# Nine steps of the first local attention set between the last steps of the linear attention

## The edit

The linear attention no longer opens a block; its programs become the first phase of the layers' block. Steps 0 to 8 of the first local attention are issued behind its steps 35 to 38 and 40 to 44. The PSUM banks of the later phases are renumbered, so that each bank is free when the local attention takes it, and the local attention's tiles are ordered so that they reuse memory of the linear attention. The four scalings of the rotation tables, which were issued together at step 36, are issued one each at steps 32 to 35. GpSimd's `modulate` has lag 14 for 13. The preload of ScalarE's table in the first local attention goes, and one memset of the MLP's `mT` covers its last chunk alone and is issued at step 10.

```diff
 class Phase:
-    def __init__(self, stages, first, n, between=None, begin=None):
+    def __init__(self, stages, first, n, between=None, begin=None, longer=None, more=0):
...
-            if 0 <= s - lag < self.n:
+            if 0 <= s - lag < self.n + (self.more if f is self.longer else 0):
                 f(self.first + s - lag)
...
-                unrolled([(keys, 0), (modulate, 13), (distances, 0)], 0, between={16: lambda: prepare_next.gpsimd(gp)})
+        return Phase([(keys, 0), (modulate, 14), (distances, 0)], 0, TILES, begin=begin,
+                     between={16: lambda: given.gpsimd(gp)})
...
-                between[36] = lambda: prepare_next.vector(dve)
+        for k in range(4):
+            between[TILES + k] = lambda k=k: given.vector(dve, k)
...
+    last = TILES - 1
+    left = {0: (v_q, last), 1: (a_rr, last), 2: (a_s, last), 3: (v_prod, last), 4: (v_base, last), 5: (v_base, last),
+            6: (v_og, last), 7: (v_res[1], last)}
+    return (sync, gpsimd, vector, scalar, tensor), left
...
-    BANKS = ((0, 1, 2, 3, 4, 5, 6, 7), (0, 1, 2, 6, 7, 5, 4, 3))
+    BANKS = ((2, 3, 5, 0, 4, 6, 1, 7), (2, 3, 5, 1, 7, 6, 4, 0))
...
-                         begin=lambda: nc.scalar.preload_act_table_set("natural_log_exp_and_others"))
+                         begin=(lambda: nc.scalar.preload_act_table_set("natural_log_exp_and_others")) if l else None)
...
-    BANKS = ((0, 1, 2), (5, 4, 7), 6, 3), ((0, 1, 2), (5, 7, 3), 4, 6)
+    BANKS = ((2, 3, 5), (6, 4, 7), 1, 0), ((2, 3, 5), (6, 7, 0), 4, 1)
...
-        nc.gpsimd.memset(mT[...], 1.0)
+        nc.gpsimd.memset(mT[:, :, LAST, :], 1.0)
...
-    ATT, MLP = TILES + 5, GROUPS + 4
+    LINEAR, ATT, MLP = TILES + 14, TILES + 5, GROUPS + 4
+    MERGED = {35: 0, 36: 1, 37: 2, 38: 3, 40: 4, 41: 5, 42: 6, 43: 7, 44: 8}
...
+    for s in range(LINEAR):
+        timetable.append((0, s))
+        if s in MERGED:
+            timetable.append((1, MERGED[s]))
     for l in range(DEPTH):
-        a, m = 2 * l, 2 * l + 1
-        begun = 2 if l else 0
+        a, m = 2 * l + 1, 2 * l + 2
+        begun = 2 if l else len(MERGED)
         steps = [(a, s) for s in range(begun, ATT)]
...
-                linear_attention(c, y, given.first_loads, given)
                 layers_in_one_block(c, y, given, layers, conv)
```

More of the change, by code:

```diff
@@ L201, in linear_attention @@
     MAX_STEP, MAX_SIG_LOG = 20.0, 41.0
-    with ExitStack() as ctx:
-        sb = c.sb(ctx)
+    with ExitStack() as own:
+        sb = c.sb(own)
+        ring = lambda name, n, *shape: sb("la_" + name, [P, n, *shape])
+        eps, heads = sb("la_eps", [P, 1]), sb("la_heads", [P, GH])
+        yst, ymv = ring("yst", 2, 6), sb("la_ymv", [P, TILES, 2])
+        lyv, ys, yb = (sb("la_" + n, [P, TILES]) for n in ("lyv", "ys", "yb"))
+        lms, rr = ring("lms", 2, GROUP * GH), ring("rr", 2, GROUP * GH)
+        ogT, sq = ring("ogT", 6, P), ring("sq", 3, P)
+        wog = sb("la_wog", [P, B, GH, E])
+        qe, attn = ring("qe", 3, Q_SLOTS, P), ring("attn", 3, GH, P)
+        sg, vk = ring("sg", 4, 2, P), ring("vk", 4, 2, P)
+        state = [sb(f"la_state{b}", [P, P]) for b in range(B)]
+        masks = sb("la_masks", [P, NLEV, P], U32)
+        keep = sb("la_keep", [P, P])
+        dist, dec = ring("dist", 2, 1 + SLOTS * P), ring("dec", 2, SLOTS, P)
         cT, ex4, sig4, silu = (sb(n, [P, 4]) for n in ("cT", "c_exp", "c_sigmoid", "c_silu"))
@@ L217, in linear_attention @@
-        ones, heads = sb("la_ones", [P, P]), sb("la_heads", [P, GH])
-        state = [sb(f"la_state{b}", [P, P]) for b in range(B)]
-        ring = lambda name, n, *shape: sb("la_" + name, [P, n, *shape])
+        ones = sb("la_ones", [P, P])
         rows, hT = ring("rows", 3, P), ring("hT", 3, P)
         u, ex = ring("u", 2, 3 * P), ring("ex", 2, 3 * P)
-        sg = ring("sg", 4, 2, P)
-        dist, dec = ring("dist", 2, 1 + SLOTS * P), ring("dec", 2, SLOTS, P)
         key, kend = ring("key", 2, P), ring("kend", 2, P)
-        vk = ring("vk", 4, 2, P)
@@ L226, in linear_attention @@
[L226 to L258, removed]
@@ new lines, in linear_attention, with in_turn @@
+    sem = lambda name: c.sem(ctx, "la_" + name)
+    signal = lambda name, every=1: Signal(sem(name), every=every)
+    def in_turn(name, n, every=1):
+        s = sem(name)
+        return [Signal(s, k, n, every) for k in range(n)]
+    c_in, w_in = sem("c_in"), sem("w_in")
+    x_in = [sem(f"x_in{k}") for k in range(TILES // CHUNK)]
+    g_set, v_set, a_set, p_set = sem("g_set"), sem("v_set"), sem("a_set"), sem("p_set")
+    v_xst, v_xb = in_turn("v_xst_xb", 2, CHUNK)
+    a_lx, a_xs = in_turn("a_log_xs", 2, CHUNK)
@@ new lines, in linear_attention @@
+    a_n, p_h, a_h = signal("a_n"), signal("p_h"), signal("a_h")
+    p_proj, p_vk, a_vk = signal("p_proj"), signal("p_vk"), signal("a_vk")
+    v_uz, v_uyg = in_turn("v_u", 2)
+    a_e, a_l, a_s = signal("a_e"), signal("a_l"), signal("a_s")
+    v_scan, v_q = in_turn("v_scan_q", 2)
+    g_key, g_d = signal("g_key"), in_turn("g_dist", 2)[1]
+    a_kend, a_dec = signal("a_kend"), signal("a_dec")
+    v_prod, p_att = signal("v_prod"), signal("p_att")
+    v_m, v_base = signal("v_m"), signal("v_base")
@@ new lines, in linear_attention @@
+    p_o = signal("p_o")
+    v_st, v_og = in_turn("v_st_og", 2)
+    a_sq, p_ms = signal("a_sq"), signal("p_ms")
+    a_lms, a_rr = in_turn("a_log_rr", 2, GROUP)
+    p_wo = signal("p_wo")
+    v_res = in_turn("v_res", 2)
+    v_bn, v_mv = in_turn("v_bn_mv", 2)
+    a_ly, a_ys = in_turn("a_log_ys", 2, GROUP)
+    v_yb, a_yn = signal("v_yb", GROUP), signal("a_yn")
+    g_ym = in_turn("g_ym", 2)
+    batch = lambda t: t // NT
+    last_of = lambda t, n: t % n == n - 1
+    N = lambda t: dist[:, t % 2, 1:1 + P]
@@ new lines, in linear_attention, with sync @@
+    slot = lambda t, k: dist[:, t % 2, 1 + P * k:1 + P * k + P]
+    value = lambda t: vk[:, t % 4, 0, :]
+    kendT = lambda t: vk[:, (t + 2) % 4, 1, :]
+    hd = lambda h: slice(GD * h, GD * h + GD)
+    def sync(sp):
+        for k, name in enumerate(("L0_c", "L1_c")):
+            sp.dma_start(cT[:, 2 * k:2 * k + 2], inp[name].rearrange("b e -> e b")).then_inc(c_in, 16)
+        for k, name in enumerate(("L0_wmod", "L1_wmod")):
+            sp.dma_start(wmod[:, k, :], inp[name]).then_inc(c_in, 16)
+        x_rows = row_tiles(inp["L0_attn_x"])
+        sp.dma_start(c.x[:, 0:CHUNK, :], x_rows[:, 0:CHUNK, :]).then_inc(x_in[0], 16)
+        for t, name in ((c.ident, "ident"), (wk, "L0_attn_Wk"), (wq, "L0_attn_Wq"), (wv, "L0_attn_Wv"),
+                        (g1, "L0_attn_G1"), (g2, "L0_attn_G2"), (wo, "L0_attn_Wo"),
+                        (masks, "level_masks")):
+            sp.dma_start(t[...], inp[name]).then_inc(w_in, 16)
+        sp.dma_start(delta[:, 1:2], inp["L0_attn_delta"].unsqueeze(1)).then_inc(w_in, 16)
+        sp.dma_start(norm_w[:, :], inp["L0_attn_norm_w"].unsqueeze(1)).then_inc(w_in, 16)
+        for k in range(1, TILES // CHUNK):
+            i = slice(CHUNK * k, CHUNK * k + CHUNK)
+            sp.dma_start(c.x[:, i, :], x_rows[:, i, :]).then_inc(x_in[k], 16)
+        given.first_loads(sp, g_ym[1])
@@ new lines, in linear_attention, with gpsimd, keys, distances @@
+    W_LOADS = 10
+    def gpsimd(gp):
+        def keys(t):
+            v_scan.wait(gp, t)
+            a_kend.wait(gp, t - 2)
+            nc.gpsimd.tensor_tensor(key[:, t % 2, :], u[:, t % 2, 0:P], dist[:, t % 2, 0:P], ALU.subtract)\
+              .then_inc(g_key.sem, 1)
+        def distances(t):
+            a_dec.wait(gp, t - 2)
+            g_key.wait(gp, t)
+            def blocks(h, *aps):
+                return [ap.rearrange("p (n w) -> p n w", w=2 * h) for ap in aps]
+            h = HALVES[0]
+            to, n, by_key, k = blocks(h, slot(t, 1), N(t), slot(t, LV + 2), key[:, t % 2, :])
+            border = n[:, :, h - 1:h].broadcast_to([P, P // (2 * h), 2 * h])
+            nc.gpsimd.tensor_tensor(to, n, border, ALU.subtract)
+            nc.gpsimd.tensor_tensor(by_key, k, border, ALU.add).then_inc(g_d.sem, 1)
+            for level, h in enumerate(HALVES[1:]):
+                count = P // (2 * h)
+                to, n, k = blocks(h, slot(t, 2 + level), N(t), key[:, t % 2, :])
+                parts = [slice(0, count)] if count != 2 else [slice(0, 1), slice(1, 2)]
+                for part in parts:
+                    border = n[:, part, h - 1:h].broadcast_to([P, count // len(parts), h])
+                    nc.gpsimd.tensor_tensor(to[:, part, 0:h], k[:, part, 0:h], border, ALU.add)
+                    last = nc.gpsimd.tensor_tensor(to[:, part, h:], n[:, part, h:], border, ALU.subtract)
+            last.then_inc(g_d.sem, 1)
+        def modulate(t):
+            a_yn.wait(gp, t)
+            rows_t, b = y[:, t, :], batch(t)
+            nc.gpsimd.tensor_tensor(rows_t, rows_t, c.mod[:, 0, b, CB, :], ALU.mult).then_inc(g_ym[0].sem, 1)
+            g_ym[0].wait(gp, t)
```

(289 more changed lines are left out.)

561 lines of the change are left out of this document (118 added, 443 removed).

## What the kernel has to compute

```python
# linear attention, two heads of 64
q, v = silu(x @ Wq), x @ Wv
log_f = log_sigmoid(x @ Wk + delta); k = -expm1(log_f)
S = S * exp(g_t)[..., None] + k_t[..., None] * v_t[..., None, :]   # scan over time
o_t = einsum('bhk,bhkv->bhv', q_t, S)
o = o * sigmoid(x @ G1 @ G2)
o = o * rsqrt(mean(o * o, per head) + 1e-5) * norm_w
return o @ Wo
# then, per layer, with shifted rows h
q, k, v = split(h @ wqkv)                       # eight heads of 64
q, k = l2norm(q) * qs, l2norm(k) * ksc          # rotated, scaled by position
o = softmax(q @ k over own and previous window of 64) @ v
x = x + o @ wo
x = x + (a * gelu(g)) @ w2 + b2                 # a, g = split(layernorm(shift(x)) @ w1 + b1)
```

## Baseline

| | before |
|---|---|
| median of 3 runs | 1190.96 us |
| the profiled execution | 1192.93 us |
| its span | 1191.1 us |
| TensorE (PE) busy | 1062.0 us, 89% |
| VectorE (DVE) busy | 900.4 us, 76% |
| ScalarE (ACT) busy | 852.6 us, 72% |
| GpSimd (POOL) busy | 659.8 us, 55% |

### Profiler output for the unedited kernel

How to read it: one execution, slowest core, us unless ns; L and a number is a source line. 1 busy time by engine, 2 the same in 40 slices (tenths; PEclk the granted TensorE clock), 3 DMA queues, 4 the chain that set the end, 5 groups by cost and what they waited for, 6 DMA issues and landing times. The chain is left out here.

```text
span 1191.1 us, 33848 instructions
## 1 busy us (share of the span) xinstructions
PE 1062.0 (89%) x11683; PEld 732.0 (61%) x11683; DVE 900.4 (76%) x2972; ACT 852.6 (72%) x2682; POOL 659.8 (55%) x1070
## 2 busy tenths in 40 slices
PE   5799996599999999789799999998899788899996
PEld 3566774267777776555477777776566477853442
DVE  4689998478888888555688888887586544279998
ACT  3578885488988898323588988897344756568886
POOL 1478986688888888200588888887233300002222
PEclk9599998799999999889999999999999899999998
DMA  7000000011321211131112121212001133200000
GB/s 236 2 1 8 14 2 2 15 41 46 71 54 45 52 45 46 38 118 34 40 37 51 41 46 46 47 37 48 19 2 37 43 104 87 75 6 17 17 19 18
DMA packets 66494, 50.79 MB, mean 43 GB/s; under 512 B 42262, under 2 KB 53442, under 8 KB 66050
## 3 DMA queue, kind: packets, MB, share of 16 engines
q1 hardware_dynamic: 66339, 48.84, 15.9%
HBM read 21.41 MB, written 2.38 MB: 20 GB/s over the span
## 5 line engine op out<-in xcount | busy, mean ns | idle before, releaser
L1168 PE MATMUL psum<-wa_wqkv,wa_hT 128*128 128x512 f32 x384 | 188.6, 599 | 4.4 <-DVE wa_tmp L1032 3.2
L1124 ACT ACTIVATE wa_p<-psum,wa_nb 128x128 f32<-128x128 f32 x512 | 184.2, 399 | 4.3 <-DVE wa_nb L1048 4.2
L1048 DVE CUSTOM_DVE_ANT_0 psum<-psum,wa_bias 128x128 f32<-128x128 f32 x512 | 133.0, 323 | 51.4 <-PE psum L1197 51.4
L1014 POOL TENSOR_TENSOR wa_p<-wa_p,wa_rrs 128x512 f32<-128x512 f32 x128 | 133.1, 1040 | 47.8 <-DVE wa_rrs L1057 47.8
L1710 POOL TENSOR_TENSOR ex_total<-ex_total,mod 128x128 f32<-128x128 f32 x32 | 15.5, 483 | 219.5 <-DVE ex_total L1838 219.5
L1124 ACT ACTIVATION_READ_ACCUMULATOR wa_p<-psum,wa_nb 128x1 f32 x512 | 122.9, 240 | 0.0
L1885 ACT ACTIVATE ex_yw<-psum,ex_w 128x128 f32<-128x128 f32 x384 | 107.1, 402 | 20.1 <-DVE ex_w L1814 7.7
L1956 PE MATMUL psum<-ex_wc,ex_hT 128*128 128x512 f32 x256 | 117.9, 603 | 3.4 <-DVE ex_yw L1821 2.1
L985 POOL TENSOR_TENSOR wa_qr<-wa_qr,wa_tmp 128x512 f32<-128x512 f32 x64 | 82.0, 1281 | 64.4 <-DVE wa_tmp L1032 64.4
L1134 ACT ACTIVATE wa_pT<-psum 128x512 f32<-128x512 f32 x128 | 76.6, 599 | 39.6 <-PE psum L1177 39.6
L1177 PE MATMUL psum<-ident,wa_p 128*128 128x128 f32 x512 | 80.8, 281 | 10.1 <-ACT wa_kT L1117 3.2
(11 more groups left out here) (258 smaller groups left out, 3018.3 us busy)
## 6 DMA issues: line engine op xcount, KB each, us to landing
wa_vm<-wa_v SPq DMA_DIRECT2D x127, 128.0 KB, 2.3
cv_toep<-cv_zpad SPq DMA_DIRECT2D x32, 136.0 KB, 2.6
cv_toep<-cv_zpad SPq DMA_DIRECT2D x16, 264.0 KB, 4.0
wa_tabs<-in_rotations_dram SPq DMA_DIRECT2D x2, 2048.0 KB, 7.7
wa_rows<-y_rows SPq DMA_DIRECT2D x31, 128.0 KB
wa_rows<-y_rows SPq DMA_DIRECT2D x31, 127.0 KB
x_rows<-in_L_attn_x_dram SPq DMA_DIRECT2D x4, 512.0 KB, 6.3
out_dram<-x_rows SPq DMA_DIRECT2D x32, 64.0 KB, 1.5
```

Source lines behind the costliest of these rows:

```text
L1014: nc.gpsimd.tensor_tensor(p, p, cols_bc(rrs[:, t % 2, r, :], P), ALU.mult)\
L1048: m = nc.vector.tensor_tensor_reduce(out=s, in0=s, in1=edges, scale=-1.0, scalar=MAX_FLOAT, op0=ALU.add, op1=ALU.min, accum_out=nb[:, t % ...
L1124: e = nc.scalar.activation(pr[:, t % 2, r, h, :], sim_bank[r][:, P * h:P * h + P], ACT.Exp, bias=nb[:, t % 2, r, h:h + 1], scale=-1.0, acc ...
L1168: nc.tensor.matmul(bank, hT[:, t % 3, :], wqkv[:, INNER * k:INNER * k + INNER], start=True, stop=True).then_inc(done.sem, 1)
```

## Expected

Linear attention runs at VectorE's pace, local attention at TensorE's, with a hole between. Starting 16 us earlier, less 3 to 5 us for sharing, plus 2 to 4 us back, was taken as 16 us off 1190.96: 1175 us, range 1168 to 1183.

## On the chip

The kernel needs nearly the same time, 0.26% less.

| | before | after |
|---|---|---|
| median of 20 runs each | 1191.01 us | 1186.43 us |
| the profiled execution | 1192.93 us | 1187.2 us |
| its span | 1191.1 us | 1185.4 us |

The ratio of the times is 0.9974 with a 95% interval of 0.9962 to 0.9987: about 3 us (0.26% of 1191) are gained where 16 were forecast. The two medians lie 4.6 us apart, at the edge of that interval; the text goes by the ratio.

The account below looks back on a forecast made before the run.

Parts of the forecast that it names:

- the stretch between the phases is a hole: In 200:220 and 220:240 TensorE is busy only 5.22 and 13.14 us; later work hangs on the first local attention transpose.
- the first transpose comes 16 us earlier: Local attention's first transpose at about 203 us instead of 219.10: tables start at 198.19, plus 5.14 us of scaling.
- the leftover work costs the filling steps 3 to 5 us: Local attention's filling steps: leftover residual and normalizing work of the linear attention shares them, estimated 3 to 5 us lost.
- the clock that stays up and the table load that goes give 2 to 4 us back: Between the attentions: a clock that stays up and the dropped 1.28 us table load return 2 to 4 us.
- The sum: Whole kernel: 16 us earlier start, 3 to 5 us lost, 2 to 4 us back; 16 us off expected.
- The second count: 200 to 240 us: 22.60 us of VectorE work at steady share 17.43 in 20 takes 26 us, so 14 us go.
- The way named for the other side: Merged steps: in-order queues wait for each other, nine steps losing about 2.1 us each; kernel about 1195 us; slower 0.03.

## Review

### Why the prediction was wrong

The forecast was 1175 us (1168 to 1183), 16 us off; measured are 1186.43 us and a ratio of 0.9974 to before, some 3 us.

The main cause: merging put the linear attention's residual on VectorE behind a whole local attention step, while TensorE's next output projection waits for that residual and all later TensorE work stands behind the projection. Each of steps 37 to 39 of the linear attention became a round trip between the two engines, 8.6 us of TensorE idle in all, and from the first transpose of the local attention to the ninth it took 66.8 us for 54.9. Before the change TensorE waited as long for the residual (8.3 us), but ahead of the local attention, and 5.5 of it behind the table scalings; with nothing merged and the scalings spread it was 3.1 us. With VectorE's first four attention steps issued one step later, and nothing else altered, that wait fell to 2.0 us. The transition, from the last transpose of the linear attention to the ninth of the local attention, fell from 91.2 to 86.3 us (93.8 before the change), and the kernel took 0.9949 of before (0.9934 to 0.9963; 1183.1 us).

Step by step:

- That the stretch between the phases is a hole, that the local attention behind it is bound by TensorE and that all later work moves with its start: held where it was measured. From the ninth transpose of the local attention to the 32nd it takes 181.4 us before and 181.5 after.
- That the first transpose comes 16 us earlier, the 5 us of table scaling paid ahead of it: held within 2 us. It comes 24.5 us after the last transpose of the linear attention, 38.9 before, so 14.5 us earlier. The scalings cost 6 us there (the last output product ends 23.4 us after that transpose, against 17.2 before and 17.2 with the scalings put back together).
- That the leftover work costs the filling steps 3 to 5 us: this term failed. From the first to the ninth transpose it took 54.9 us before and 66.8 after, 11.9 more. It was priced as the sharing of leftover residual and normalizing work, and VectorE's busy time in the transition is indeed unchanged (67.7 and 68.5 us). What was lost first is order: 5.7 of the 11.9 us came back with VectorE's order alone. The term also left out TensorE's own leftover work, output projections that are busy 4.5 us in the fill. With the first merged step put behind step 40, where TensorE has no linear attention work left, the fill took only 56.3 us while the other engines still had leftover work.
- That the clock that stays up and the table load that goes give 2 to 4 us back: failed for the clock. The granted clock over the transition is 0.85 in both kernels, so its level of 1.2 GHz came as often, and in the fill it fell from 0.93 to 0.85. Before, that level lay mostly where TensorE had little to do; after, more of the fill's matmuls ran at it, and the projections of q, k and v took 23.4 us for 21.6. The table load of 1.28 us was not taken apart: the kernel with nothing merged lacks it too, and took 0.9991 of before.
- The sum: its terms leave 13 to 17 us of gain, and 16 were taken, the better end.
- The second count, VectorE's 22.60 us of work at its steady share: it took for granted that two interleaved pipelines reach the share that one alone has. VectorE's work was 67 to 69 us in all six kernels, and the same work took 86 to 94 us.
- The way named for the other side, that the in-order queues of two phases wait for each other in merged steps, was the mechanism that came true, at a part of its size: three steps and 8.6 us instead of nine steps and 19 us, because TensorE's last linear attention work is in step 39. It was put at a 3% chance for a slower kernel and at nothing in the likeliest case. Its price for one step was 2.1 us, from 16 us over some eight steps, which is 2.0.

The Trainium skill says the same of queues in general: in its page PSUM — Partial Sum Buffer, section Engine vs sequencer instructions, ScalarE's, VectorE's and GpSimdE's queues are strict FIFO and matmuls start in program order. The trace agrees: during the 4.28 us wait of an output projection no attention matmul behind it starts.

What stays open: of the 11.9 us by which the fill grew, the order on VectorE accounts for 5.7 (66.8 to 61.0). The other 6 were not taken apart by a run. By the trace five of them are TensorE at work and one is TensorE idle: with VectorE's order altered it is busy 52.1 us in the fill and idle 9.0, where before the change it was busy 47.0 and idle 7.9. Output projections that before were made ahead of the fill hold 3.5 us of the work, and the granted clock in the fill is 0.88 for 0.93. TensorE's listed waits for ScalarE and GpSimd in the fill are no longer after the change than before (4.0 and 5.4 us). Two halves for the projection's result within one PSUM bank, which might cut the loop, were not tried: TensorE would write a bank that VectorE reads with nothing to order them. The Trainium skill (the same page, section PSUM bank collisions raise a hardware error) counts accesses of two engines at the same time to different columns of one bank, within the same 32 partitions, as a collision too; no run here shows it.

### What to carry to other kernels

When two software pipelines are merged on in-order engines, list the waits in which an early engine needs a late one within a step (here: a single-buffered PSUM bank, written at lag 8 and read at lag 9), and see what now stands ahead of the releasing instruction on the other queue. If it is a step of the other pipeline that itself depends on the waiting engine, the engines take turns; shift the merge points per engine, or merge only where that wait has ended. Price a merge by these round trips first and by spare busy time second: here VectorE's busy time was unchanged, and the order on its queue alone was worth 4.9 us of the transition. And count the other engine's leftover work as well: here TensorE's output projections moved into the fill.

### What the runs showed that was not expected

The granted clock at the kernel's start differs between executions of the same instructions. In the windows view 20:70 the kernel before and the changed one, in this order:

```profile
20.00:70.00 50.00, 35.50 (x302) 26.50 (x302) 33.54 (x103) 29.10 (x72) 25.02 (x91) 0.69 0.09 32
```

```profile
20.00:70.00 50.00, 34.65 (x357) 25.09 (x357) 37.24 (x114) 33.26 (x82) 28.55 (x104) 0.86 0.09 30
```

At 0.69 the ninth transpose of the linear attention came at 69.4 us, at 0.86 at 64.7: 4.7 us, more than the change is worth. It isn't the change that does it: the kernel with VectorE's order altered had 0.69 and 69.6 us, the one merged from step 40 had 0.86 and 64.7. Of the 5.7 us by which the two profiled spans differ, this is most; the linear attention's transposes stay 4.7 us apart from the 9th tile to the 32nd. The transition gives 2.6 us more, and behind the 32nd transpose of the local attention 1.4 us are lost again (735.7 us before, 737.2 after). The end differs between executions too: the changed kernel and the one with VectorE's order altered are together at that transpose (448.2 us in both), and then take 737.2 and 732.9 us for the same work, with a granted clock of 0.96 and 1.00 in the window 960:1040. So the spans of two single executions would have told a false story. The transition, measured from a landmark of its own execution, is free of what came before and behind it, but it too was read once for each kernel.
